# Three PSUM banks for the transposed scores and two for the natural scores of a softmax layer

## The diff under test

The natural scores get two banks in strict turn, the transposed scores three. An element has 40 units, which three doesn't divide, so the last unit of an element takes bank 1 again, and a table names the unit that had a bank before. That table passes from the natural to the transposed scores.

```diff
-    nat = [m.ps(f"nat{i}") for i in range(3)]
-    st = [m.ps(f"st{i}") for i in range(2)]
+    nat = [m.ps(f"nat{i}") for i in range(2)]
+    st = [m.ps(f"st{i}") for i in range(3)]
...
     def nat_bank(i):
-        return nat[i % 3 if i < 39 else 1]
+        return nat[i % 2]

     def nat_before(i):
+        return i - 2
+
+    def st_bank(i):
+        return st[i % 3 if i < 39 else 1]
+
+    def st_before(i):
         return {0: -4, 1: -1, 2: -2, 39: 37}.get(i, i - 3)
...
-                i, bank = (5 * q + u) % 2, st[(5 * q + u) % len(st)]
+                i, bank = (5 * q + u) % 2, st_bank(5 * q + u)
...
-                since(e, s[f"exp{(5 * p + u) % 2}_done"], 20 * b + (5 * p + u - len(st)) // 2 + 1)
-                bank = st[(5 * p + u) % len(st)]
+                last = st_before(5 * p + u)
+                since(e, s[f"exp{last % 2}_done"], 20 * b + last // 2 + 1)
+                bank = st_bank(5 * p + u)
```

## The computation

```python
scores = jnp.einsum('bhtc,bhkc->bhtk', q, k) * scale
scores = jnp.where(causal, scores, -jnp.inf)
attn = jax.nn.softmax(scores, axis=-1)
out = jnp.einsum('bhtk,bhkc->bhtc', attn, v)
```

## The kernel as it stood

| | before |
|---|---|
| median of 3 runs | 1998.3 us |
| the profiled execution's own time | 1999.43 us |
| its span in the profile | 1997.6 us |
| granted clock of TensorE, mean | 0.970 |
| softmax layer, first to last score matmul | about 150 to 970 us |
| busy in the stretch 350 to 450 us: PE / DVE / ACT / POOL | 97.84 / 80.55 / 63.38 / 29.48 us |
| granted clock in that stretch | 0.98 |
| L594 (maximum, with its read-out), busy | 480.0 + 144.4 us |
| L521 (exponential), busy | 374.8 us |

### Its profile

The page is one execution under the profiler, slowest core; times in us unless marked ns, Lnnn a source line. Parts: engine busy times, 40 slices in busy tenths (PEclk is TensorE's granted clock), DMA queues, the critical chain, the costliest instruction groups (busy, mean ns, idle before and its releaser), DMA issues. The chain is left out here.

```text
span 1997.6 us, 50078 instructions
## 1 busy us (share of the span) xinstructions
PE 1873.1 (94%) x16538; PEld 1517.6 (76%) x16538; DVE 1398.6 (70%) x4193; ACT 1068.5 (53%) x2005; POOL 545.8 (27%) x802
## 2 busy tenths in 40 slices
PE   7988999999999999999599999997899999999995
PEld 5776677676777677776389999996688888888885
DVE  5547888787878787877366666665576776777663
ACT  3534666666666566665343333332566657566562
POOL 0033222222222222222211112112134343433423
PEclk9997999999999999999889999998899999999998
DMA  8955454454545444444231111101202121111101
GB/s 215 234 139 91 89 100 98 96 99 92 99 95 98 96 97 95 97 90 79 95 120 43 42 42 42 56 28 40 78 26 70 36 68 34 38 64 34 58 26 46
DMA packets 72001, 159.09 MB, mean 80 GB/s; under 512 B 17869, under 2 KB 25510, under 8 KB 71078
## 3 DMA queue, kind: packets, MB, share of 16 engines
q1 hardware_dynamic: 69798, 156.82, 33.0%
q10 hardware_dynamic: 2048, 0.53, 0.1%
HBM read 79.10 MB, written 27.33 MB: 53 GB/s over the span
## 5 line engine op out<-in xcount | busy, mean ns | idle before, releaser
L594 DVE CUSTOM_DVE_ANT_0 soft_nat<-soft_nat,soft_neg_mask 128x512 f32<-128x512 f32 (+3 forms) x1024 | 480.0, 514 | 124.8 <-PE soft_nat L667 106.2
L521 ACT ACTIVATE soft_pT<-soft_st 128x512 f32<-128x512 f32 x640 | 374.8, 600 | 296.2 <-PE soft_st L682 282.3
L499 POOL TENSOR_SCALAR_AFFINE_SELECT soft_pT<-soft_pT 128x256 f32<-128x256 f32 (+1 forms) x384 | 177.8, 485 | 579.2 <-ACT soft_pT L521 541.4
L682 PE MATMUL soft_st<-soft_pack 97*128 97x512 f32 (+3 forms) x1024 | 296.4, 351 | 18.9 <-ACT soft_pT L521 9.2
L667 PE MATMUL soft_nat<-soft_pack 96*128 96x512 f32 (+3 forms) x1024 | 283.0, 338 | 9.2 <-DVE soft_mcol L594 5.0
L667 PEld LDWEIGHTS soft_nat<-soft_pack 96*128 96x128 f32 x1024 | 177.3, 193 | 62.9 <-issue 30.9
L682 PEld LDWEIGHTS soft_st<-soft_pack 97*128 97x128 f32 x1024 | 166.2, 191 | 55.3 <-ACT soft_pT L521 29.8
L1720 ACT ACTIVATE ffn_g<-ffn_up 128x512 f32<-128x512 f32 x128 | 76.7, 599 | 217.8 <-PE ffn_up L1782 217.0
L698 PE MATMUL soft_pv<-soft_pT,soft_vaug 128*32 128x512 f32 (+3 forms) x2048 | 168.6, 448 | 1.5 <-ACT soft_oT L536 1.5
L997 POOL TENSOR_SCALAR_AFFINE_SELECT lin_pT<-lin_pT 128x512 f32<-128x512 f32 x128 | 79.3, 641 | 240.2 <-ACT lin_pT L1023 240.0
L1797 PE MATMUL ffn_down<-ffn_w_hi,ffn_g_lo 128*128 128x256 f32 x512 | 144.8, 283 | 0.0
(11 more groups left out here) (245 smaller groups left out, 4261.1 us busy)
## 6 DMA issues: line engine op xcount, KB each, us to landing
soft_pack<-soft_split SPq DMA_DIRECT2D x768, 64.0 KB, 2.4
set_raw<-in_ab SPq DMA_DIRECT2D x64, 320.0 KB, 15.5
soft_ln_x<-in_x SPq DMA_DIRECT2D x16, 512.0 KB, 3.6
soft_late<-in_x SPq DMA_DIRECT2D x16, 512.0 KB, 3.9
x_after<-soft_late SPq DMA_DIRECT2D x16, 512.0 KB, 2.7
ffn_x<-x_after SPq DMA_DIRECT2D x16, 512.0 KB, 4.1
x_after<-ffn_x SPq DMA_DIRECT2D x16, 512.0 KB, 2.9
lin_ln_x<-x_after SPq DMA_DIRECT2D x16, 512.0 KB, 4.1
```

Source lines behind the costliest of these rows:

```text
L499: e.affine_select(out=part, in_=part, pattern=[[0, part.shape[1]], [1, P]], compare_op=ALU.is_ge, fill=0.0, base=0, channel_multiplier=-1) ...
L521: e.activation(dst, bank[:], ACT.Exp, scale=float(HD) ** -0.5).then_inc(s[f"exp{i}_done"], 1)
L594: mm = e.tensor_tensor_reduce(bank[:, at:at + keys], bank[:, at:at + keys], neg_mask[:, S - keys:S], 1.0, LOWEST, ALU.add, ALU.max, cols[: ...
L682: mm = e.matmul(bank[:, at:at + S - P * t], pack[0:rows, 1, hd, P * t:P * t + P], pack[0:rows, 0, hd, P * t:S], start=True, stop=True, ski ...
```

## Forecast, written ahead of the run

The prediction took TensorE's order of work in the softmax layer as the bound: 45 us added less 25 us returned makes 20 us slower, 1998.3 + 20 = about 2018 us, range 1986 to 2048 us.

## On the chip

The kernel now needs 3.6% more time.

The change makes the kernel slower: 2070.84 us (median of 4 runs, 2069.61 to 2071.36) against 1997.47 us, a ratio of 1.0361 (95% interval 1.0344 to 1.0377). That is 73 us, where 20 us were forecast, and it lies outside the range of 1986 to 2048 us. The profiled execution has a span of 2067.8 us (before: 1997.6), so 70 us of the loss can be read in the trace. All of it is in the softmax layer: the first natural-score matmul starts at 149.3 us and the last transposed one at 1037.7 us, where before they started at 150.5 and 968.7 us.

The account below looks back on a forecast made before the run.

Parts of the forecast that it names:

- 63 us at most: Softmax layer, natural-score units waiting for the maximum two units back: 1.36 us in 17.6 us, 8%, over 820 us; upper estimate.
- 45 us of it taken: Softmax layer: the part of the 63 us of natural-score waits that the prediction counted as added time.
- three places in a stretch of 17.6 us: Natural-score weight loads at 701.00, 706.70 and 715.18, expected to wait 0.40, 0.31 and 0.65 us for maxima, together 1.36 us.
- a wait at one place lets VectorE catch up for the next: Natural-score waits in the softmax layer: a reason given for calling the 63 us an upper estimate.
- 25 us of the 39 as really returned: Transposed-score matmuls wait for the exponential three units back, not two: at most 39 us of waits go, 25 us counted.
- a single place: Transposed-score wait at 701.45, right behind a natural-score wait: said to be swallowed by it in either kernel.

## Looking back

### Why the prediction was wrong

**The main cause.** The kernel became 73 us slower because, with two banks, TensorE may not start a natural-score unit until the maximum two units back is read out, and VectorE reads it late wherever other work stands ahead of it. Idle time ahead of the natural scores' weight loads rose from 62.9 to 163.7 us. Shown by experiment: with VectorE's maxima shortened to the last 128 keys of each row, and with its split of the second half of h moved two slots later (a slot is one natural and one transposed unit; an element of the batch has 40), the changed kernel took 1990.7 us (ratio 0.9964), level with the kernel before with equally short maxima (1991.6 us, 0.9981). The late split alone took the changed kernel from 2070.8 to 2028.9 us and left the kernel before at 1999.0 us.

**Right: what bounds the kernel and which way it goes.** The prediction said that TensorE's order of work sets the pace, that the third natural bank covers VectorE's lag, and that its loss outweighs the gain. These three stand. The engines behind TensorE only waited longer: VectorE's idle time until a natural-score matmul rose from 106.2 to 164.2 us.

**Wrong: the size of the added waits, "63 us at most", and 45 us of it taken.** It came from three places in a stretch of 17.6 us of the trace before, where the start of a natural unit's weight load was compared with the end of the maximum two units back, scaled to the layer. At those places (slots 32, 36 and 2 of an element) it was good: it gave 0.40, 0.31 and 0.65 us, and the changed kernel waits 0.30 and 0.41 us on average at the first two and 0.62 us in the ordinary element shown at the third. But the idle time ahead of the natural scores rose by 101 us, 6.3 us an element, where 63 us would be 3.9. The stretch that was read ended at about 717 us, 3 us short of the place that costs most, slot 7. In the kernel before, the timeline has it plainly:

```profile
720.33 0.43 DVE L257 CAST soft_ln_h_hi<-soft_ln_h 128x512 fp32r<-128x512 f32 x1
...
720.47 0.19 PEld L667 LDWEIGHTS soft_nat<-soft_pack 96*128 96x128 f32 x1
...
720.79 0.69 DVE L259 TENSOR_TENSOR soft_ln_h_lo<-soft_ln_h,soft_ln_h_hi 128x512 fp32r<-128x512 f32 x1
...
721.40 0.69 DVE L594 CUSTOM_DVE_ANT_0 soft_nat<-soft_nat,soft_neg_mask 128x512 f32<-128x512 f32 x1
...
722.01 0.14 DVE L594 DVE_READ_ACCUMULATOR2_ANT soft_mcol<- 128x1 f32 x1
```

The weight load at 720.47 starts 1.68 us before the maximum two units back is read out (722.01 and 0.14). The same comparison that gave the three waits gives 1.68 us here, and the changed kernel waits 1.77 us at this slot in the mean, in 15 of the 16 elements. The other place missed is the loop's turn, where VectorE stands still for 2 us and the wait is 2.75 us. Slots 6, 8, 12, 16, 17 and 27, with 0.3 to 0.5 us each, lay outside the stretch as well. An upper estimate from a sample holds only if the sample covers the whole period, which is two elements here, 80 slots or about 102 us, since the loop turns after every second element. Made at all 640 units of the layer, the same comparison on the trace before gives 144 us, which is an upper estimate of the 101 us measured.

**Wrong: "a wait at one place lets VectorE catch up for the next".** This was the reason to take 45 of 63 us. Moving the split of h two slots later in the changed kernel cut the wait of slot 7 from 1.77 to 0.23 us and took away 42 us of time, and no other slot's wait grew by more than 0.1 us. So the wait of slot 7 had spared the later ones nothing.

**Wrong: "25 us of the 39 as really returned".** The 39 us of waits for exponentials did vanish from the trace, down to 1.4 us, but nothing of them was returned in time. With two transposed banks beside the two natural ones the kernel took 2070.2 us, the same as with three, and waited 2.8 us for exponentials. TensorE's waits for maxima give ScalarE its time; one wait stood in the other's shadow. The prediction saw this for a single place and should have applied it to the sum. The 39 us were also too large a bound: they add 29.8 us ahead of weight loads and 9.2 us ahead of matmuls, and in the trace's records the 9.2 us lie wholly inside the 29.8.

**Missing: the clock.** The prediction had no term for it. The stretch of 190 to 950 us in the kernel before; the granted clock is the third number from the end:

```profile
190.00:950.00 760.00, 741.90 (x5463) 538.47 (x5461) 614.83 (x2353) 483.62 (x983) 218.75 (x417) 0.99 0.49 94
```

the same stretch in the changed kernel:

```profile
190.00:950.00 760.00, 713.36 (x4976) 502.62 (x4975) 568.46 (x2144) 443.84 (x900) 199.90 (x379) 0.96 0.44 87
```

and in the changed kernel with the split of h two slots later:

```profile
190.00:950.00 760.00, 732.73 (x5254) 522.24 (x5255) 595.13 (x2249) 465.47 (x944) 208.53 (x398) 0.98 0.47 91
```

Most long waits end in, or are soon followed by, some microseconds at 1.2 GHz in place of 2.4 (granted 0.71 in the 5 us behind slot 7 of one element): so it is with 17 of the 19 longest waits of the matmuls in this stretch of the changed kernel (1.5 to 2.8 us each). Full-speed time lost is the span times what is missing in the mean clock: 1997.6 x 0.030 = 60 us before, 2067.8 x 0.043 = 89 us after, 29 us more. With the late split it is 2033.1 x 0.035 = 71 us, 18 us less than in the changed kernel.

The sums don't close exactly. For the late split, 26 us of waits and 18 us of clock make 44 us, and the spans of these two executions differ by 35 us (the medians of the runs by 42). For the whole change, 101 us of natural waits, less 48 us of idle time ahead of the transposed scores, plus 29 us of clock are 82 us, and the spans differ by 70. Gaps of the weight loader lie partly behind matmuls still running: the matmuls' own idle time in the layer rose from 26 to 57 us, and with the late split it was 36 us. With 31 us of this and 27 us of clock inside the layer, 58 of the 70 us are accounted for, and 12 stay open. No run held the clock up through the waits, so its share of 27 to 29 us is an estimate from these figures and not isolated.

The Trainium skill, "TensorE: Matmul & The Clock Gate", in the section "HAM oscillation — how this bites in real kernels", takes the penalty as the throttled time times the share of the clock that is missing; the figures for the clock above are worked out in that way, and no run here isolates them. The same page, in "A second HAM failure mode: psum-queue depth-cycling", tells of a kernel whose turn through PSUM banks lets TensorE idle often enough for its clock to go down and up again; the trace agrees, with 0.96 in place of 0.99.

### What to carry to other kernels

How many banks a ring needs can't be read from the reader's mean load alone: VectorE was busy about 80% of the time before, and a bank less cost 73 us. Go through one whole period of the trace, the loop's turn included, and at each unit compare the start of the write with the end of the read n units back; a read that ends later is about what a ring of n banks costs there. Over all units of this layer the differences add up to 144 us, where 101 us of idle time were measured, so take the sum as an upper estimate, and expect the long waits to bring falls of TensorE's clock with them. Both a lighter reader and a better order help: maxima over the last 128 keys only took the changed kernel from 2070.8 to 2013.4 us, and moving one lump of the reader's work behind the read that is waited for brought 42 us with two banks, and nothing with three. A wait that the change would take away is worth nothing if a longer one on the same engine covers it.

### What the runs showed of the hardware

VectorE at 75% busy (568 of 760 us) can hold TensorE up for long: in the changed kernel 121.0 us of idle time ahead of the natural scores' weight loads and 50.4 us ahead of their matmuls end with its maxima, against 18.0 and 5.0 us before (the two rows partly stand still together). The Trainium skill, "Perfetto Trace Analysis", section "Optimization Strategy", says that the same gap coming back on the engine that should be full can mean too little PSUM for the next tile; here the gap of slot 7 comes back in 15 of the 16 elements, 1.77 us in the mean, and it closes with a third bank (0.00 us) as well as with a shorter lag (0.23 us with the split two slots later).

At each of the five turns of the loop inside the layer VectorE and ScalarE stand still for about 2 us with nothing in the profile that they wait for (in all 10.7 and 10.9 us in the changed kernel), and TensorE, which works ahead of them, soon waits for them. The changed kernel's timeline has it at one turn:

```profile
707.68 0.60 ACT L529 ACTIVATE soft_pT<-soft_st 128x512 f32<-128x512 f32 x1 [2.14 <-issue]
...
708.31 0.70 DVE L602 CUSTOM_DVE_ANT_0 soft_nat<-soft_nat,soft_neg_mask 128x512 f32<-128x512 f32 x1 [2.03 <-issue]
```

TensorE waited there until 709.12, for the maximum. In the kernel before a turn cost it a wait as well, but for the exponential, since the transposed scores had the two banks:

```profile
664.57 0.80 PE L682 MATMUL soft_st<-soft_pack 97*128 97x512 f32 x1 [1.58 <-ACT soft_pT L521]
```

The clock fell behind single waits of 1.75 and 2.75 us ahead of weight loads (1.49 and 2.49 us ahead of the matmuls; granted 0.71 and 0.66 in the 5 us after them), on a TensorE that had been busy 4.63 of 5 us in the stretch before that of the first wait. I had not expected that of waits so short. It does not fall behind each of them: two waits of 1.5 us, some 10 us behind a turn of the loop, had no fall after them.
